# Attention plus mixture of experts on eight cores: silu in one ScalarE operation for batch 0, gating weights by tanh, and new instruction orders

### Which function is being tuned?

```
xn  = layernorm(x)                                # x (32, 256, 128)
att = softmax(rope(xn wq) rope(xn wk)' / sqrt(8)) (xn wv) wo          # 16 heads of 8
g   = top-2 of softmax(xn Wg), normalised to sum 1                    # 16 experts of 64
moe = sum over the 2 experts of g * (silu(xn We_gate) * (xn We_up)) We_down
shared = sigmoid(xn Wsg) * (silu(xn Ws_gate) * (xn Ws_up)) Ws_down    # 256 hidden
out = x + att + moe + shared
```

### What was edited?

For chunks 0 to 9 (batch 0) ScalarE writes silu(gate) directly and VectorE's `act` is gone; the result is twice as small as before, so the gating weights of batch 0 carry 1 in place of one half. The gating weights come from tanh(gap / 2) in place of exp and a reciprocal. Silu and exp are in different table sets of ScalarE, so the sets are loaded by hand: one at the start, one before the first exp of `main`. All five orders are new.

```diff
+SILU_BATCHES = 1
+SILUS = SILU_BATCHES * CHUNKS
 # scalar
+            nc.scalar.preload_act_table_set("silu_and_others")
             act_e.wait_ge(warm_zeros_set, 1)
...
-                    act_e.wait_ge(gap_done, 2 * (b + 1))
-                    act_fn(gap_exp[:, :, :], gap[:, :, :], ACT.Exp).then_inc(gap_exp_done, 1)
+                    act_e.wait_ge(gap_done, b + 1)
+                    if b > 0:
+                        act_e.wait_ge(pair_w_done, 2 * b)
+                    act_fn(gap_tanh[:, :, 0:1], gap[:, :, :], ACT.Tanh, scale=0.5)
+                    act_fn(gap_tanh[:, :, 1:2], logits[:, :, E:E + 1], ACT.Tanh, scale=0.5).then_inc(gap_tanh_done, 1)
...
                 elif name == "main":
+                    n = H * b + s
+                    if n == 0:
+                        nc.scalar.preload_act_table_set("exp_and_others")
...
                 elif name == "tanh":
                     act_e.wait_ge(gu_filled, n + 1)
-                    if n > 1:
-                        act_e.wait_ge(act_done, n - 1)
-                    act_fn(tanh[:, n % 2, :], gu_bank[n % 2][:, 0:S], ACT.Tanh, scale=0.5).then_inc(tanh_done, 1)
+                    gate = gu_bank[n % 2][:, 0:S]
+                    if n < SILUS:
+                        if n > 1:
+                            act_e.wait_ge(hidden_u_done, n - 1)
+                        act_fn(act[:, n % 2, :], gate, ACT.Silu).then_inc(tanh_done, 1)
+                    else:
+                        if n - 2 >= SILUS:
+                            act_e.wait_ge(act_done, n - 2 - SILUS + 1)
+                        act_fn(tanh[:, n % 2, :], gate, ACT.Tanh, scale=0.5).then_inc(tanh_done, 1)
 # vector, gating
-                    v.tensor_tensor(gap[:, :, 0], top[:, :, 1], top[:, :, 0], ALU.subtract).then_inc(gap_done, 1)
-                    v.tensor_scalar(gap[:, :, 1], logits[:, :, E], -1.0, None, ALU.mult).then_inc(gap_done, 1)
+                    if b > 0:
+                        dve.wait_ge(gap_tanh_done, b)
+                    v.tensor_tensor(gap[:, :, :], top[:, :, 0:1], top[:, :, 1:2], ALU.subtract).then_inc(gap_done, 1)
...
-                    v.tensor_scalar(gap_one[:, :, :], gap_exp[:, :, :], 1.0, None, ALU.add).then_inc(gap_step, 1)
-                    v.reciprocal(gap_rec[:, :, :], gap_one[:, :, :]).then_inc(gap_step, 1)
-                    v.tensor_scalar(pair_w[:, :, 0:1], gap_rec[:, :, 0:1], 0.5, None, ALU.mult).then_inc(gap_step, 1)
-                    v.scalar_tensor_tensor(out=pair_w[:, :, 1:2], in0=gap_exp[:, :, 0:1], scalar=0.5,
-                                           in1=gap_rec[:, :, 0:1], op0=ALU.mult, op1=ALU.mult).then_inc(gap_step, 1)
+                    part = 0.5 if b < SILU_BATCHES else 0.25
+                    v.tensor_scalar(pair_w[:, :, 0:3:2], gap_tanh[:, :, :], part, part, ALU.mult, ALU.add)
+                    v.tensor_scalar(pair_w[:, :, 1:2], gap_tanh[:, :, 0:1], -part, part, ALU.mult, ALU.add)
 # vector, hidden_u
-                    dve.wait_ge(act_done, n + 1)
+                    if n < SILUS:
+                        dve.wait_ge(tanh_done, n + 1)
+                    else:
+                        dve.wait_ge(act_done, n - SILUS + 1)
 # PE_ORDER, where batch 0's scans begin
-up.9 scan.0.0 scan.0.1 down.0 up.10 scan.0.2 up.11 scan.0.3 down.1 scan.0.4 scan.0.5 down.2 scan.0.6 down.3
-xnT.3 scan.0.7 up.12 scan.0.8 max.0.0 down.4 scan.0.9
+up.9 down.0 scan.0.0 scan.0.1 up.10 scan.0.2 up.11 scan.0.3 scan.0.4 down.1 down.2 scan.0.5 scan.0.6 down.3
+scan.0.7 down.4 scan.0.8 up.12 max.0.0 xnT.3 up.13 scan.0.9
 # its end
-out.3 down.35 down.36 down.37 outT.3 wo.2 down.38 down.39 wo.3
+out.3 wo.2 down.33 down.34 outT.3 down.35 down.36 down.37 down.38 wo.3 down.39
 # DVE_ORDER, its end
-act.39 out.3 hidden_u.39 wo.2 y.3 wo.3
+act.39 hidden_u.38 hidden_u.39 wo.2 wo.3 y.3
```

More of the change, by code:

```diff
@@ L102 @@
 PE_ORDER = """
-warm.0 warm.1 warm.2 warm.3 xnT.0 vg.0 rope.0.0 rope.0.1 up.0 up.1 xnT.1 gates_b.0.3 gates_b.0.0 vg.1 rope.1.0
-rope.1.1 up.2 up.3 gates_b.0.1 up.4 xnT.2 up.5 gates_b.0.4 gates_b.0.2 vg.2 up.6 up.7 rope.2.0 rope.2.1 up.8
-up.9 scan.0.0 scan.0.1 down.0 up.10 scan.0.2 up.11 scan.0.3 down.1 scan.0.4 scan.0.5 down.2 scan.0.6 down.3
-xnT.3 scan.0.7 up.12 scan.0.8 max.0.0 down.4 scan.0.9 down.5 scan.0.10 down.6 scan.0.11 up.13 scan.0.12 main.0.0
-scan.0.13 main.0.1 down.7 main.0.2 scan.0.14 up.14 scan.0.15 main.0.3 rope.3.0 main.0.4 main.0.5 scan.1.0 up.15
@@ L108 @@
[L108 to L122, removed]
+warm.0 warm.1 warm.2 warm.3 xnT.0 vg.0 rope.0.0 up.0 up.1 rope.0.1 gates_b.0.3 up.2 xnT.1 gates_b.0.0 vg.1 up.3
@@ new lines @@
+rope.1.0 rope.1.1 gates_b.0.1 gates_b.0.4 up.4 up.5 xnT.2 gates_b.0.2 vg.2 up.6 up.7 rope.2.0 rope.2.1 up.8 up.9
+down.0 scan.0.0 scan.0.1 up.10 scan.0.2 up.11 scan.0.3 scan.0.4 down.1 down.2 scan.0.5 scan.0.6 down.3 scan.0.7
+down.4 scan.0.8 up.12 max.0.0 xnT.3 up.13 scan.0.9 down.5 scan.0.10 up.14 scan.0.11 down.6 scan.0.12 main.0.0
+main.0.1 scan.0.13 down.7 scan.0.14 main.0.2 main.0.3 scan.0.15 down.8 scan.1.0 main.0.4 main.0.5 down.9
+rope.3.0 up.15 scan.1.1 main.0.6 max.0.1 main.0.7 up.16 rope.3.1 scan.1.2 pv.0.0 scan.1.3 scan.1.4 up.17 vg.3
@@ new lines @@
+scan.1.5 scan.1.6 main.0.8 up.18 scan.1.7 main.0.9 main.0.10 scan.1.8 down.10 max.1.0 main.0.11 down.11 scan.1.9
+scan.1.10 main.0.12 up.19 main.0.13 scan.1.11 scan.1.12 main.0.14 up.20 scan.1.13 main.0.15 scan.1.14 down.12
+scan.1.15 pv.0.1 scan.2.0 main.1.0 scan.2.1 main.1.1 up.21 max.1.1 main.1.2 main.1.3 scan.2.2 up.22 scan.2.3
+down.13 scan.2.4 down.14 main.1.4 scan.2.5 main.1.5 up.23 scan.2.6 scan.2.7 down.15 main.1.6 main.1.7 out.0
+up.24 main.1.8 scan.2.8 max.2.0 pv.1.0 scan.2.9 scan.2.10 main.1.9 up.25 main.1.10 scan.2.11 scan.2.12 up.26
@@ new lines @@
+down.16 scan.2.13 main.1.11 down.17 scan.2.14 main.1.12 scan.2.15 down.18 main.1.13 scan.3.0 main.1.14 down.19
+main.1.15 scan.3.1 scan.3.2 main.2.0 up.27 scan.3.3 main.2.1 main.2.2 max.2.1 pv.1.1 scan.3.4 scan.3.5 main.2.3
+main.2.4 up.28 scan.3.6 main.2.5 main.2.6 up.29 main.2.7 out.1 scan.3.7 outT.0 up.30 main.2.8 scan.3.8 main.2.9
+pv.2.0 scan.3.9 down.20 max.3.0 down.21 main.2.10 main.2.11 scan.3.10 down.22 up.31 down.23 scan.3.11 main.2.12
+main.2.13 scan.3.12 down.24 down.25 main.2.14 scan.3.13 scan.3.14 main.2.15 up.32 main.3.0 main.3.1 scan.3.15
@@ L123 @@
+pv.2.1 main.3.2 max.3.1 main.3.3 up.33 wo.0 main.3.4 down.26 out.2 main.3.5 main.3.6 up.34 down.27 main.3.7
+outT.1 up.35 pv.3.0 main.3.8 main.3.9 up.36 up.37 main.3.10 down.28 main.3.11 down.29 main.3.12 wo.1 main.3.13
+down.30 main.3.14 down.31 main.3.15 up.38 down.32 outT.2 pv.3.1 up.39 out.3 wo.2 down.33 down.34 outT.3 down.35
+down.36 down.37 down.38 wo.3 down.39
 """
 ACT_ORDER = """
-pad.0.1 moment.0 xn.0 xnT.0 vg.0 round.0 pad.0.0 gap_exp.0 moment.1 tanh.0 round.1 xn.1 tanh.1 xnT.1 parts.0.1
@@ L127 @@
[L127 to L140, removed]
+pad.0.1 moment.0 pad.0.0 xn.0 xnT.0 vg.0 round.0 gap_tanh.0 moment.1 tanh.0 round.1 xn.1 round.2 gates_b.0.3
+parts.0.1 tanh.1 xnT.1 parts.0.3 gates_b.0.0 vg.1 moment.2 tanh.2 round.3 tanh.3 gap_tanh.1 round.4 gates_b.0.1
@@ new lines @@
+gates_b.0.4 xn.2 tanh.4 xnT.2 parts.1.1 tanh.5 gates_b.0.2 moment.3 tanh.6 parts.1.3 tanh.7 vg.2 tanh.8 tanh.9
+tanh.10 parts.2.1 gap_tanh.2 xn.3 tanh.11 max.0.0 tanh.12 send_shift.0.0.0 parts.2.3 xnT.3 tanh.13 main.0.0
+main.0.1 tanh.14 main.0.2 main.0.3 main.0.4 main.0.5 tanh.15 max.0.1 main.0.6 main.0.7 tanh.16 send_shift.0.1.0
+tanh.17 vg.3 main.0.8 main.0.9 main.0.10 max.1.0 tanh.18 main.0.11 heads_t.0.0 main.0.12 parts.3.1
+send_shift.1.0.0 main.0.13 main.0.14 main.0.15 tanh.19 parts.3.3 tanh.20 main.1.0 main.1.1 max.1.1 tanh.21
@@ new lines @@
+send_shift.1.1.0 heads_t.0.1 main.1.2 main.1.3 main.1.4 tanh.22 main.1.5 main.1.6 main.1.7 tanh.23 max.2.0
+tanh.24 send_shift.2.0.0 main.1.8 tanh.25 heads_t.1.0 main.1.9 main.1.10 main.1.11 tanh.26 main.1.12 main.1.13
+main.1.14 main.1.15 main.2.0 gap_tanh.3 tanh.27 max.2.1 main.2.1 send_shift.2.1.0 main.2.2 heads_t.1.1 main.2.3
+main.2.4 tanh.28 main.2.5 main.2.6 main.2.7 outT.0 tanh.29 main.2.8 tanh.30 heads_t.2.0 main.2.9 max.3.0
+main.2.10 send_shift.3.0.0 main.2.11 main.2.12 tanh.31 main.2.13 main.2.14 main.2.15 main.3.0 main.3.1 tanh.32
@@ L141 @@
+main.3.2 main.3.3 heads_t.2.1 max.3.1 tanh.33 main.3.4 send_shift.3.1.0 main.3.5 main.3.6 tanh.34 main.3.7
+tanh.35 outT.1 main.3.8 main.3.9 tanh.36 main.3.10 tanh.37 main.3.11 main.3.12 main.3.13 main.3.14 main.3.15
+heads_t.3.0 tanh.38 outT.2 heads_t.3.1 tanh.39 outT.3
 """
 DVE_ORDER = """
-norm.0.0 norm.0.1 gating.0.0 gating.0.1 split.0 norm.1.0 norm.1.1 gating.0.2 gating.0.3 rope.0.0 gating.0.4
-gating.0.5 rope.0.1 gating.0.6 parts.0.0 norm.2.0 act.0 hidden_u.0 parts.0.2 act.1 norm.2.1 parts.0.4 hidden_u.1
@@ L146 @@
[L146 to L160, removed]
@@ L161 @@
-wo.1 act.37 hidden_u.36 hidden_u.37 act.38 hidden_u.38 act.39 out.3 hidden_u.39 wo.2 y.3 wo.3
```

(86 more changed lines are left out.)

### What does the profiler show before the change?

One profiled execution on the slowest core, in us unless ns is written; L12 is line 12 of the kernel. 1 busy time (PEld: TensorE's weight loads), 2 busy tenths in 40 slices (PEclk: granted clock), 3 DMA queues, 4 the chain that ended last, 5 costly groups with the idle time before them and its releaser, 6 DMA issues.

```text
span 125.6 us, 3275 instructions; the slowest of 8 cores (124.8 to 125.6 us)
## 1 busy us (share of the span) xinstructions
PE 117.2 (93%) x1136; PEld 98.4 (78%) x1136; DVE 97.5 (78%) x281; ACT 77.8 (62%) x193; POOL 57.8 (46%) x73
## 2 busy tenths in 40 slices
PE   6948599999999999999999999999999999999990
PEld 4738499998779995989598799859599778697990
DVE  6258999999999999999998988969896703318351
ACT  7549898772572774487796265857577545684410
POOL 6971298969979500027497000000089306402430
PEclk9999999999999999999999999999999999999999
DMA  4899504444464185910004270068203931000002
GB/s 67 142 257 341 222 8 125 133 120 130 112 142 122 41 203 144 226 30 9 0 1 127 70 186 10 3 149 176 61 10 89 214 73 50 0 0 32 18 0 83
DMA packets 7676, 12.34 MB, mean 98 GB/s; under 512 B 1644, under 2 KB 5868, under 8 KB 6892
## 3 DMA queue, kind: packets, MB, share of 16 engines
q1 hardware_dynamic: 7404, 12.10, 38.2%
q10 hardware_dynamic: 256, 0.03, 0.2%
HBM read 9.91 MB, written 2.15 MB: 96 GB/s over the span
## 4 chain that ended last, share of the span: by engine, by line
PE 74%; DVE 8%; DMA 7%; issue 3%; ACT 3%; SPq 1%; POOL 1%; ACTq 0%; DVEq 0%
PE gu_bank L427 17%; PE pv_bank L523 12%; PE y_bank L579 11%; PE a_bank L488 11%; PE v_bank L498 10%; DMA const<-consts 5%; PE a_bank L477 4%; DVE neg_max L835 3%; DMA rows<-shift 3%; PE v_bank L427 2%; PE a_bank L465 2%; DVE act L849 1%; DVE hidden L857 1%; PE v_bank L552 1%; PE v_bank L535 1%
## 5 line engine op out<-in xcount | busy, mean ns | idle before, releaser
L934 POOL TENSOR_TENSOR hidden<-hidden,gates_b 128x256 f32<-128x256 f32 x40 | 28.3, 735 | 52.0 <-DMA gates_b<-gates_dram 41.5
L683 ACT ACTIVATE probs<-a_bank 128x512 f32<-128x512 f32 x64 | 37.1, 597 | 20.0 <-PE a_bank L488 16.7
L835 DVE TENSOR_REDUCE neg_max<-v_bank 128x2 f32<-128x512 f32 x64 | 42.3, 681 | 4.4 <-PE v_bank L498 4.3
L427 PE MATMUL gu_bank<-xnT_high,weights_high 128*128 128x256 f32 x80 | 25.3, 316 | 0.3 <-DVE weights_low L400 0.3
L579 PE MATMUL y_bank<-const,hidden 128*128 128x128 f32 x160 | 23.8, 275 | 0.0
L498 PE MATMUL v_bank<-rows 123*128 123x256 bf16 x128 | 23.2, 274 | 0.2 <-DVE neg_max L835 0.2
L849 DVE SCALAR_TENSOR_TENSOR act<-tanh,gu_bank 128x256 f32<-128x256 f32 x40 | 16.3, 410 | 9.0 <-ACT tanh L704 8.9
L488 PE MATMUL a_bank<-rows 125*128 125x256 bf16 x128 | 22.6, 273 | 0.3 <-DMA rows<-shift 0.3
L427 PE MATMUL gu_bank<-xnT_low,weights_high 128*128 128x256 f32 x80 | 22.6, 282 | 0.0
L427 PE MATMUL gu_bank<-xnT_high,weights_low 128*128 128x256 f32 x80 | 22.5, 281 | 0.0
L704 ACT ACTIVATE tanh<-gu_bank 128x256 f32<-128x256 f32 x40 | 15.2, 383 | 10.3 <-PE gu_bank L427 10.0
(11 more groups left out here) (85 smaller groups left out, 151.8 us busy)
## 6 DMA issues: line engine op xcount, KB each, us to landing
gates_b<-gates_dram SPq DMA_DIRECT2D x6, 576.0 KB, 7.3
const<-consts SPq DMA_DIRECT2D x6, 256.0 KB, 8.4
parts_dram<-parts SPq DMA_DIRECT2D x4, 384.0 KB, 3.3
rows<-parts_dram SPq DMA_DIRECT2D x8, 192.0 KB
rows<-parts_dram SPq DMA_DIRECT2D x4, 256.0 KB
const<-consts SPq DMA_DIRECT2D x1, 704.0 KB, 8.6
rows<-parts_dram SPq DMA_DIRECT2D x4, 128.0 KB
out<-xin SPq DMA_DIRECT2D x4, 128.0 KB, 1.7
```

Of the source, the lines that this page charges most:

```text
L427: last = mm(dst, w[i], x_parts[j], start=(n == 0), stop=(n == len(PASSES) - 1))
L683: act_fn(probs[:, n % PB, :, :], src[:, :].rearrange("p (t s) -> p t s", t=T), ACT.Exp, scale=SCALE).then_inc(a_free, 1)
L835: v.tensor_reduce(neg_max[:, half, at, :], src[:, :].rearrange("p (t k) -> p t k", t=T), AX_X, ALU.max, negate=True).then_inc(v_free, 1)
L934: g.tensor_tensor(at, at, gates_b[b % DEPTH][:, min(ch, PAIRS), :], ALU.mult).then_inc(hidden_done, 1)
```

### What were the times without the change?

| of the kernel before | value |
|---|---|
| time, median of 3 runs | 128.55 us |
| the profiled execution | 127.17 us, span of its slowest core 125.6 us |
| TensorE busy | 117.2 us, 93% |
| VectorE busy | 97.5 us, 78% |
| ScalarE busy | 77.8 us, 62% |
| GpSimd busy | 57.8 us, 46% |
| granted TensorE clock | 1.000 on all cores |
| chain that ended last | PE 74%, DVE 8%, DMA 7%, issue 3%, ACT 3% |
| 30 to 35 us: busy PE, DVE, ACT, POOL | 4.79, 5.00, 2.13, 5.00 us |
| 35 to 45 us: busy PE, DVE, ACT, POOL | 9.77, 10.00, 5.96, 6.75 us |

### What happened to the run time?

Change in run time: -1.0%.

The kernel after takes 127.0 us (median of 16 runs, 125.64 to 128.12), the kernel before in the same comparison 128.74 us (127.19 to 129.3): ratio 0.990, interval 0.9866 to 0.9934, so 1% faster. The forecast was 127.0 us.

A forecast was written before the change was run, and what follows sets the result against it. TensorE was taken to bound most of the kernel, VectorE about 26 to 37 us. Gaps of 1.5 us plus 0.4 us at the end, less about 0.4 us, took 128.55 to 127.0 us, range 125.2 to 129.2 us.

The forecast's parts named there:

- TensorE bounds the kernel, and only its gaps can be won: Whole kernel: TensorE bounds most of it and keeps its products; VectorE bounds about 26 to 37 us, where TensorE has gaps.
- About 1.5 us of gaps between the first scan and the fifth down product, all of it to be had: From 29.26 to 37.20 us, 7.9 us hold about 6.4 us of TensorE work, so about 1.5 us can be recovered.
- The sum of 1.5 us: Whole kernel: 1.5 us of gaps plus 0.4 us at the end, less about 0.4 us for imperfect order and silu.
- Ten operations less on VectorE are more than the gaps need, so they fill them: About 26 to 37 us: ten `act` operations, 4.1 us, exceed the 1.5 us of gaps; the rest becomes VectorE idle time.
- The second table load costs nothing: At about 35 us: the load takes ScalarE 1.28 us, but ScalarE is busy under half the time, so nothing was counted.
- 0.4 us at the end, one addition in place of two: Kernel's end: two 0.42 us additions after TensorE's last product become one, as `wo.3` is added while `down.39` runs.
- Silu priced like tanh: ScalarE's silu in batch 0: no row prices it; about 0.4 us was deducted for it and imperfect order together.
- The way to the other side, new waits of some 3 us: TensorE's full stretch: new orders and the load before `main.0.0` add waits, giving 131.2 us; slower by over 2%, chance 0.08.

### Why the prediction came true, and where its steps did not

The main cause of the 1%: the operations taken from VectorE and the new orders together halve TensorE's lost time while batch 0's first maxima are taken, from 1.5 to 0.8 us between the first scan and the first transposed maxima. The rest of the 1.5 us by which the cores at full clock became faster is 0.3 us between these maxima and the last batch, and, as medians over cores that differ by more, 0.4 us ahead of the first scan and 0.1 us in the last batch. Neither part of the change does it alone. With silu in one operation but the old orders the kernel took 130.16 us, where the kernel before took 128.27 us (cores at full clock 126.7 against 125.4 us), and 125.5 us on such cores once the table load was hidden too. With the new orders but the old operations it took 131.58 us (129.1 us). Together they give 127.0 us (123.9 us).

- **TensorE bounds the kernel, and only its gaps can be won: right.** The length of its steps, an estimated 112 us, is the same in both kernels; the time that it loses up to its last gate-and-up product fell from 10.5 to 9.0 us, and the spans fell by the same 1.5 us.
- **About 1.5 us of gaps between the first scan and the fifth down product, all of it to be had: the size of the gaps right, the share too large.** The loss over that stretch was 1.5 us and is 0.8 us now, so half of it was won.
- **The sum of 1.5 us: right by luck in part.** Its terms were 1.5 us of gaps and 0.4 us at the end, less 0.4 us. The runs have some 0.75 us of the gaps, nothing at the end, and about as much again in places that the prediction had called nearly full or had not counted.
- **Ten operations less on VectorE are more than the gaps need, so they fill them: this step failed.** With the old orders, taking `act` away for chunks 8 and 9 alone or for all ten gave the same 126.7 us, and with the load hidden the ten gave the time of the kernel before. The relief of the first eight ended in front of VectorE's part of batch 2's rope. With silu, the old orders and the load hidden VectorE waited 0.62 us for GpSimd there, and the rope starts at 28.05 us, at 28.11 us in the kernel before and at 28.07 us in the kernel after. The new order of VectorE puts work into this idle time, the picking of batch 2's experts, which had stood between the maxima, and it takes three maxima in place of two ahead of the `act` of chunk 10. With two `act` operations fewer as well, the last maximum that the first transposed maxima need starts at 35.34 us in place of 36.11 us. The traces show these moves; none of them was tried by itself.
- **The second table load costs nothing: true for this kernel, but not for the reason given.** ScalarE is indeed busy for less than half of 30 to 35 us, but the load does not stand there: it stands at 38.9 us, in front of the first exp, whose bank TensorE waits for. It is free because the new order has the gate-and-up product of chunk 13 earlier, so that the load ends at 40.17 us and the exp starts at 40.19. With the load put behind the wait for the first main product, cores at full clock took 125.1 us in place of 123.9 us, and in the old orders its place cost 1.2 us as well (126.7 against 125.5 us). The Trainium skill, page "ScalarE: Activation LUTs", section "What ACT_TABLE_LOAD costs", gives 1,283 ns for the load and about 1,380 ns of drain on top; by that a switch is 2.66 us. The 1,283 ns agree with the trace. The drain does not show here: with silu and the old orders, where the exp's product had been issued at 39.85 us, tanh ends at 40.19 us, the load starts at 40.21 and ends at 41.49, and the exp starts at 41.51, so a switch costs 1.3 us.
- **0.4 us at the end, one addition in place of two: failed, it is 0.** The kernel before already had one of the two additions under TensorE's last product. Its end, and then that of the kernel after:

```profile
122.02 0.61 PE L552 MATMUL v_bank<-const,out_t 128*128 128x128 f32 x4
122.22 0.42 DVE L867 TENSOR_TENSOR xin<-y_bank,xin 128x256 f32<-128x256 f32 x1 [0.47 <-PE y_bank L579]
122.75 0.42 DVE L891 TENSOR_TENSOR xin<-v_bank,xin 128x256 f32<-128x256 f32 x1
```

```profile
120.56 0.61 PE L585 MATMUL y_bank<-const,hidden 128*128 128x128 f32 x4
120.76 0.42 DVE L913 TENSOR_TENSOR xin<-v_bank,xin 128x256 f32<-128x256 f32 x1 [1.51 <-PE v_bank L558]
121.29 0.42 DVE L889 TENSOR_TENSOR xin<-y_bank,xin 128x256 f32<-128x256 f32 x1
```

  In both, one addition of 0.42 us follows 0.1 us behind the end of the last product. Two pieces in the chain behind one another had been read as both coming after TensorE.
- **Silu priced like tanh: right**, 376 ns.
- **The way to the other side, new waits of some 3 us:** not here, but both halves of the change by themselves are such cases, at 1.6% and 2.9% over the time before. Of the first, the place of the table load alone is 1.2 of 1.3 us.

What stays open: which moves in the orders bring the gains outside the stretch of the first maxima, and how much of the half that was won inside it is due to each move there. Putting the value products of the last batch ahead of the scores that wait for a DMA, in the kernel before, only put a wait for exp in the place of the DMA's and made it 0.7 us slower. The tanh form of the gating weights was not tried alone.

### What carries over to other kernels?

Work taken from an engine is worth what its order lets the next waited-for operation move forward: look in that engine's list for the first item that waits for somebody else, because the relief ends there. So judge an operation and the order around it as one change; each half can be slower than the start. A table load belongs where ScalarE waits anyway, and right in front of the operation that an engine is waiting for it costs nearly its full length (1.2 of 1.28 us here).

### What did the runs show of the hardware?

A few cores run the same program with TensorE's clock at half for some microseconds. The window of 12 to 14 us in the kernel after, core 2 and then core 1:

```profile
12.00:14.00 2.00, 2.00 (x12) 2.00 (x11) 1.28 (x7) 1.78 (x6) 1.57 (x3) 0.50 0.94 332
```

```profile
12.00:14.00 2.00, 1.99 (x20) 1.79 (x20) 1.78 (x9) 1.58 (x6) 1.41 (x3) 1.00 0.81 290
```

Core 2 is granted 0.50, which is 1.2 of 2.4 GHz, and issues 12 products where core 1 issues 20. The fall comes between 10 and 12 us (granted 0.70 in the mean) and is over by 16 us. What TensorE did before it differs between the cores. Core 2 alone has this wait of TensorE, for a normalised input:

```profile
6.76 0.44 PE L450 MATMUL a_bank<-const,xn 128*128 128x128 f32 x2 [0.64 <-ACT xn L664]
```

Its TensorE is busy 7.22 of the first 10 us, that of the seven others 7.98 to 8.16 us. This is no rule: in the kernel with silu, the old orders and the early load, core 0 fell with 7.19 us of the first 10, and cores 2 and 7 did not with 7.14 and 7.20. What decides there was not tried. Such a core takes 1.5 us longer in the median after and 1.8 us before, about as much as the whole change brings. As the slowest of eight cores counts, it is in most of the times after and in half of those before.
